# Two-layer gated attention with a mixture of experts: the first stage's parameter loads on ScalarE's DMA queue, and its weights split in pieces

## The chip, the cores and the metric

One core of a Trainium2 chip runs the whole program in one launch. The metric is the device time of one execution in microseconds (us), by its median over repeated executions. A profiled execution, with its trace, is a separate one.

The engines: TensorE (PE in the rows; its weight loads are PEld) multiplies matrices, VectorE (DVE) and ScalarE (ACT) do elementwise work, GpSimd (POOL) small elementwise work and indirect transfers, SyncE (SP) issues transfers. SP and ACT have a DMA queue each (q1 and q10 in the rows); both feed the core's 16 DMA engines.

## The reference, cut to what matters

```python
x = x + tanh(g_xattn[0]) * cross_attention(layernorm(x), ctx)      # layer 0, the stage that changes
x = x + tanh(g_ffn[0]) * moe(layernorm(x))                         # 32 experts, 4 per row
x = x + tanh(g_xattn[1]) * attention_with_relative_bias(layernorm(x), ctx, rel)
x = x + tanh(g_ffn[1]) * (layernorm(x) @ sign(weight).T)

def cross_attention(latents, context):       # 8 batches, 256 rows of 256, 16 heads of 64
    lat = layernorm(latents) * ln_l_w + ln_l_b
    c = layernorm(context) * ln_c_w + ln_c_b
    q = lat @ Wq                              # 256 x 1024
    k, v = split(c @ Wkv)                     # 256 x 1024 each
    p = softmax(clip(q k^T / 8, -11, 11))     # per head
    return (p v) @ Wo + bo
```

The table `rel` (16 x 65) is needed in the third step only. Its band matrix is built by a detour: layer 0 writes a padded copy of each row 128 times to DRAM (scratch_rel, 16 x 128 x 511 numbers, 4088 KB), and later a skewed read makes the band of it.

## The kernel before, in words

Layer 0 is the function `xattn0`. Its engines run programs of their own and meet at semaphores only; each engine takes its instructions in the order in which the code was written. The work is staged by batch b (8 of them) and by pair of heads j (8 per batch). While batch b is in its slot, the projections of batch b + 1 are woven in between its pairs (`USES`). Batch 0 has nobody ahead of it, so its projections (`FIRST`) stand by themselves at the start: this is the prologue, and the change lies in it.

**The prologue.** SP issues the inputs of batch 0 (`load(0)`: rows of x and of the context), nine small parameter transfers (`params_loaded`: four normalisation vectors into `affine`, `bo_row`, two `gates`, `wg_rows`, `rel_in`), the three 1 MB weights Wq, Wk, Wv, `load(1)`, Wo and three shared weights. ACT and PE each wait for all nine parameters (lines 847 and 980): ACT for the tanh of the gates, PE for turning `wg_rows`; PE then waits for ACT's copy of the turned rows. DVE waits for the tanh (line 765) before its first work on the inputs. Then come the normalisations (`front`, four steps, with GpSimd's reciprocal roots between them), the turning of context and latents on PE, the scaling on ACT, and the split of each in a high and a low part (`take("ctx")`, `take("lat")`). A weight is split the same way: ACT writes a rounded copy (`w_hi`), DVE subtracts it from the original (`w_lo`). A product is then three matmuls, and the projections q0, k0, q1, ... v3 go in turns through two PSUM banks, each emptied by ACT.

**The bias table.** DVE fills `relpad` and writes the negated `rel` into it (lines 772 to 775). SP waits for that (line 578), issues the store to scratch_rel (line 579), then the inputs of batch 2 (`load(2)`), then waits for the store to end, and issues 40 zero stores and `load(3)`.

**Slot 0.** At pair j, PE multiplies the scores of pair j + 2, then the values of pair j, then a projection of the next batch. The values of pair j wait for DVE's `clip` of its probabilities. DVE's order in slot 0 is clip 2, clip 3, clip 4, `front(2, 0)` (statistics of batch 2, which waits for `load(2)`), clip 5, and so on: lines 732 and 743.

## Time and profile before

| | us |
|---|---|
| median of 3 runs | 1123.02 |
| lowest, highest | 1122.54, 1132.97 |
| the profiled execution | 1124.2 |
| its span, first instruction to last | 1122.5 |

Busy shares of the span: PE 89% (998.5 us), DVE 54%, ACT 48%, POOL 31%; mean granted clock of TensorE 0.946. Layer 0 takes roughly the first 480 us, the experts the next 275, the second attention layer the rest. PE's busy digit is low in the very first of the page's 40 slices (28 us each) and at two or three boundaries of stages. The profiled execution is 1.2 us above the median.

Read the page by stage: PE's share is an average, and only a stretch in which PE idles can give time back; whether a stretch is shortened for good depends on who waits next.

### The profile page before, as it was taken

To read this page: it belongs to the slowest core of one execution; us is meant where nothing else is said; L and a number is where in the kernel's file an instruction comes from. 1 tells how busy PE (TensorE), PEld (TensorE's weight loads), DVE (VectorE), ACT (ScalarE), POOL (GpSimd) and SP (SyncE) were. 2 spreads that over 40 slices of the span, in tenths; PEclk is the share of its full clock that TensorE was granted. 3 is DMA by queue.
4 is the path that set the end of the run, shared out by engine and by line. 5 is a ranking of instruction groups with operands and counts; after the bars stand their busy time and mean duration, and the time that the engine had idled before them with its cause. 6 is when DMAs were issued, how large, how long until landed. Compare 5 with 4: busy or idle time off the path is not lost. (4 is left out here: it accounts for less than half of the span.)

```text
span 1122.5 us, 20924 instructions
## 1 busy us (share of the span) xinstructions
PE 998.5 (89%) x6998; PEld 776.7 (69%) x6998; DVE 602.5 (54%) x1782; ACT 536.4 (48%) x1019; POOL 344.5 (31%) x365
## 2 busy tenths in 40 slices
PE   1999999999999978788999999984599899899985
PEld 1766767676767745545899999974467677677764
DVE  4324263635454443467555555541367777766663
ACT  3544343443434232011566556641377677657762
POOL 1010003030303031413344444436765533621000
PEclk9999999999999998599999999995699999989997
DMA  7995000010001010162577777632211101100000
GB/s 235 103 267 199 1 20 33 25 53 6 34 5 39 1 38 6 63 224 66 178 216 211 217 209 210 207 115 61 72 39 39 55 22 51 42 19 19 0 10 19
DMA packets 79901, 96.24 MB, mean 86 GB/s; under 512 B 9024, under 2 KB 69872, under 8 KB 79840
## 3 DMA queue, kind: packets, MB, share of 16 engines
q1 hardware_dynamic: 62432, 68.60, 21.8%
q0 software_dynamic: 6144, 16.34, 4.6%
q10 hardware_dynamic: 11264, 10.49, 2.7%
q8 instruction: 38, 0.62, 0.2%
q14 instruction: 23, 0.19, 0.1%
HBM read 60.21 MB, written 35.64 MB: 85 GB/s over the span
## 5 line engine op out<-in xcount | busy, mean ns | idle before, releaser
L1894 ACT ACTIVATE area<-area,c_max_neg 128x256 f32<-128x256 f32 x256 | 116.5, 508 | 42.7 <-DVE c_max_neg L1821 41.3
L1821 DVE CUSTOM_DVE_ANT_0 area<-c_scores,rel_bias 128x256 f32<-128x256 f32 x256 | 97.6, 418 | 66.8 <-PE c_scores L2021 47.2
L823 ACT ACTIVATE a_probs<-a_scores 128x1024 f32<-128x1024 f32 x64 | 65.5, 1025 | 137.6 <-PE a_sums L962 137.1
L683 DVE TENSOR_SCALAR a_probs<-a_probs 128x1024 f32<-128x1024 f32 x64 | 44.4, 694 | 114.3 <-ACT a_probs L823 114.2
L2030 PE MATMUL c_turn<-ident,area 128*128 128x128 f32 x512 | 87.2, 295 | 5.9 <-ACT area L1894 5.0
L1428 PE MATMUL m_h<-m_xeT_hi,m_w_hi 128*128 128x320 f32 x256 | 80.0, 313 | 3.7 <-DVE m_xeT_lo L1288 3.7
L1161 POOL TENSOR_TENSOR m_w_lo<-m_w,m_w_hi 128x512 fp32r<-128x512 f32 x32 | 41.5, 1297 | 129.3 <-ACT m_w_hi L1315 127.8
L2030 PEld LDWEIGHTS c_turn<-ident,area 128*128 128x128 f32 x512 | 56.1, 145 | 35.1 <-issue 16.5
L1429 PE MATMUL m_h<-m_xeT_lo,m_w_hi 128*128 128x320 f32 x256 | 79.7, 311 | 0.0
L1430 PE MATMUL m_h<-m_xeT_hi,m_w_lo 128*128 128x320 f32 x256 | 79.7, 311 | 0.0
L366 POOL DMA_INDIRECT scratch_xe<-area,r_send_index x64 | 65.9, 1030 | 41.6 <-DVE r_send_index L334 24.2
L943 PE MATMUL a_scores<-a_qT,a_kT 64*128 64x256 f32 x512 | 73.8, 406 | 0.3 <-ACT a_probs L823 0.3
L957 PE MATMUL a_pv<-a_probs,a_v 128*64 128x256 f32 x512 | 72.1, 404 | 1.1 <-ACT a_oT_late L828 0.6
L2021 PE MATMUL c_scores<-c_kS,c_qS 64*128 64x256 f32 x256 | 66.0, 342 | 4.3 <-DVE c_max_neg L1821 3.6
L1652 POOL DMA_INDIRECT area<-scratch_oe,c_index_now x64 | 61.6, 963 | 23.7 <-issue 17.1
L354 POOL TENSOR_TENSOR area<-area,eps 128x2 f32<-128x2 f32 x8 | 1.9, 240 | 189.9 <-DVE area L247 180.8
L1906 ACT COPY c_pT<-c_turn 128x512 f32<-128x512 f32 x88 | 51.7, 589 | 15.9 <-PE c_turn L2030 15.6
L609 POOL TENSOR_TENSOR a_var_eps<-a_moments,eps 128x4 f32<-128x4 f32 (+1 forms) x16 | 3.6, 224 | 181.4 <-DVE a_moments L655 161.9
L1428 PE MATMUL m_out<-m_w_hi,m_e_gated_hi 128*128 128x256 f32 (+1 forms) x192 | 56.9, 296 | 0.6 <-DVE m_e_gated_lo L1292 0.6
L2021 PEld LDWEIGHTS c_scores<-c_kS,c_qS 64*128 64x128 f32 x256 | 39.3, 194 | 24.5 <-issue 12.3
L943 PEld LDWEIGHTS a_scores<-a_qT,a_kT 64*128 64x128 f32 x512 | 46.1, 188 | 11.7 <-issue 3.9
L957 PEld LDWEIGHTS a_pv<-a_probs,a_v 128*64 128x64 f32 x512 | 32.2, 140 | 31.6 <-issue 22.4
(289 smaller groups left out, 2741.3 us busy)
## 6 DMA issues: line engine op xcount, KB each, us to landing
m_w<-in_L_ffn_w SPq DMA_DIRECT2D x96, 256.0 KB, 4.0
scratch_xe<-a_zeros SPq DMA_DIRECT2D x40, 256.0 KB, 3.4
m_xe<-scratch_xe SPq DMA_DIRECT2D x32, 256.0 KB, 2.6
scratch_oe<-m_oe ACTq DMA_DIRECT2D x32, 256.0 KB, 4.4
scratch_rel<-a_prep SPq DMA_DIRECT2D x1, 4088.0 KB, 43.2
rel_bias<-scratch_rel SPq DMA_DIRECT2D x1, 3072.0 KB, 12.6
x_all<-in_x SPq DMA_DIRECT2D x8, 256.0 KB, 3.3
a_cin<-in_ctx SPq DMA_DIRECT2D x8, 256.0 KB, 3.6
```

Of the source, the lines that this page charges most:

```text
L366: self.nc.gpsimd.indirect_dma_start(out=scratch_xe, out_offset=bass.IndirectOffsetOnAxis(ap=self.send_index[p][:, t, k:k + 1], axis=0), in ...
L823: nc.scalar.activation(probs[:, g % 2], ps_scores[:, g % 2], ACT.Exp, scale=SC).then_inc(exp_ready, 1)
L943: ins = nc.tensor.matmul(ps_scores[:, j % 2, h, t, :], qkT["k"][p][rows, j, t * P:(t + 1) * P], qkT["q"][p][rows, j, :], start=True, stop= ...
L957: nc.tensor.matmul(pair_o[h * D0:(h + 1) * D0, :], v_heads[b % 2][:, t, 2 * j + h, :], probs[:, j % 2, h, t, :], start=(t == 0), stop=(t = ...
L1428: nc.tensor.matmul(out, a[0], b[0], start=first, stop=False)
L1429: nc.tensor.matmul(out, a[0], b[1], start=False, stop=False)
L1430: return nc.tensor.matmul(out, a[1], b[0], start=False, stop=last)
L1652: nc.gpsimd.indirect_dma_start(out=rows[:, t, k, :], out_offset=None, in_=scratch_oe, in_offset=bass.IndirectOffsetOnAxis(ap=index_now[:, ...
L1821: nc.vector.tensor_tensor_reduce(s_neg[:, h % 2, t, :], ps_scores[:, h % 2, t, :], rel_bias[:, h, (1 - t) * P:(1 - t) * P + S], 1.0, 3.0e3 ...
L1894: nc.scalar.activation(probs[:, h % 2, t, :], s_neg[:, h % 2, t, :], ACT.Exp, bias=max_neg[:, h % 2, t:t + 1], scale=-1.0).then_inc(probs_ ...
L2021: ins = nc.tensor.matmul(ps_scores[:, h % 2, t, :], stacked["q"][p][at, m, t * P:(t + 1) * P], stacked["k"][p][at, m, :], start=True, stop ...
L2030: ins = nc.tensor.transpose(ps_turn[:, h % 2, tk, tq * P:(tq + 1) * P], probs[:, h % 2, tq, tk * P:(tk + 1) * P], ident[:])
```

## The change

The nine parameter transfers go from SP's queue to ACT's, as ACT's first instructions. On SP the three weights follow `load(0)` directly, in the order Wk, Wv, Wq. The projections of batch 0 come in the order k0 to k3, v0 to v3, q0 to q3. The split of the weights is cut in ten column pieces (`W_PARTS`: four of k, two of v, four of q), and both halves of the split are woven between the other prologue work of ACT and of DVE; PE waits for the piece that a projection needs. DVE no longer waits for the gates before batch 0's statistics; `bo_g` and the filling of `relpad` now come behind the last piece. In `front`, for every batch, the context's rows are normalised in step 1, ahead of the latents, and no longer in step 2.

```diff
-        FIRST = ("ctx", "lat", "q0", "k0", "q1", "k1", "q2", "k2", "q3", "k3", "v0", "v1", "v2", "v3")
+        FIRST = ("ctx", "lat", "k0", "k1", "k2", "k3", "v0", "v1", "v2", "v3", "q0", "q1", "q2", "q3")
+
+        QUARTER = INNER // 4
+        W_PARTS = [(1, i * QUARTER, QUARTER) for i in range(4)] + [(2, i * 2 * QUARTER, 2 * QUARTER) for i in range(2)] + \
+                  [(0, i * QUARTER, QUARTER) for i in range(4)]
...
             load(0)
-            for i, v in enumerate((ln_l_w, ln_l_b, ln_c_w, ln_c_b)):
-                sp.dma_start(affine[:, i, :], v.rearrange("(c p) -> p c", p=P), allow_slow_non_contiguous=True).then_inc(params_loaded, 16)
-            sp.dma_start(bo_row, bo.partition_broadcast(P)).then_inc(params_loaded, 16)
-            for i, v in enumerate((g_xattn, g_ffn)):
-                sp.dma_start(gates[:, 2 * i:2 * i + 2], v.partition_broadcast(P)).then_inc(params_loaded, 16)
-            sp.dma_start(wg_rows, wg).then_inc(params_loaded, 16)
-            sp.dma_start(rel_in[:], rel).then_inc(params_loaded, 16)
-            for n, w in enumerate((Wq, Wkv[:, 0:INNER], Wkv[:, INNER:2 * INNER])):
+            for n, w in ((1, Wkv[:, 0:INNER]), (2, Wkv[:, INNER:2 * INNER]), (0, Wq)):
                 sp.dma_start(w_rows[n], w.rearrange("(c p) n -> p c n", p=P)).then_inc(w_loaded[n], 16)
...
                 elif step == 1:
                     dve.wait_ge(rstd_ready, 2 * b + 1)
                     dve.wait_ge(ready["lat"], b)
+                    dve.wait_ge(ready["ctx"], b)
+                    for t in range(T):
+                        nc.vector.tensor_scalar(cn[:, t, :], cin[p][:, t, :], moments[:, T + t, 0:1], rstd[:, T + t:T + t + 1],
+                                                ALU.subtract, ALU.mult).then_inc(cn_ready, 1)
...
                     own.wait()
-                    dve.wait_ge(ready["ctx"], b)
-                    for t in range(T):
-                        nc.vector.tensor_scalar(cn[:, t, :], cin[p][:, t, :], moments[:, T + t, 0:1], rstd[:, T + t:T + t + 1],
-                                                ALU.subtract, ALU.mult).then_inc(cn_ready, 1)
...
+            def low_weights(i):
+                n, at, size = W_PARTS[i]
+                dve.wait_ge(w_hi, i + 1)
+                nc.vector.tensor_tensor(w2[n][1][:, :, at:at + size], w_rows[n][:, :, at:at + size], w2[n][0][:, :, at:at + size].bitcast(F32),
+                                        ALU.subtract).then_inc(w_lo, 1)
+
+            for step in range(3):
+                front(0, step)
+            low_weights(0)
+            take("ctx", 0)
+            front(0, 3)
+            low_weights(1)
+            low_weights(2)
+            take("lat", 0)
+            for i in range(3, len(W_PARTS)):
+                low_weights(i)
             dve.wait_ge(gates_ready, 1)
             nc.vector.tensor_scalar(bo_g[:], bo_row, tgates[:, 0:1], None, ALU.mult).then_inc(tables_ready, 1)
             dve.wait_ge(tables_ready, 5)
-            for step in range(4):
-                front(0, step)
-            take("ctx", 0)
-            take("lat", 0)
             nc.vector.memset(relpad, 0.0).then_inc(relpad_steps, 1)
...
-            for n in range(3):
-                dve.wait_ge(w_hi, n + 1)
-                nc.vector.tensor_tensor(w2[n][1][:], w_rows[n], w2[n][0][:].bitcast(F32), ALU.subtract).then_inc(w_lo, 1)
...
+            act.dma_start(wg_rows, wg).then_inc(params_loaded, 16)
+            for i, v in enumerate((g_xattn, g_ffn)):
+                act.dma_start(gates[:, 2 * i:2 * i + 2], v.partition_broadcast(P)).then_inc(params_loaded, 16)
+            for i, v in enumerate((ln_l_w, ln_l_b, ln_c_w, ln_c_b)):
+                act.dma_start(affine[:, i, :], v.rearrange("(c p) -> p c", p=P), allow_slow_non_contiguous=True).then_inc(params_loaded, 16)
+            act.dma_start(bo_row, bo.partition_broadcast(P)).then_inc(params_loaded, 16)
+            act.dma_start(rel_in[:], rel).then_inc(params_loaded, 16)
+
+            def high_weights(i):
+                n, at, size = W_PARTS[i]
+                act.wait_ge(w_loaded[n], 16)
+                nc.scalar.copy(w2[n][0][:, :, at:at + size], w_rows[n][:, :, at:at + size]).then_inc(w_hi, 1)
+
             act.wait_ge(params_loaded, 16 * 9)
             nc.scalar.activation(tgates[:], gates[:], ACT.Tanh).then_inc(gates_ready, 1)
             act.wait_ge(wg_turned, 1)
             nc.scalar.copy(router.wgT, ps_work[:, 1, 0:C * E].rearrange("p (c e) -> p c e", c=C)).then_inc(router.wgT_ready, 1)
+            high_weights(0)
+            high_weights(1)
             take("ctx", 0)
+            high_weights(2)
+            high_weights(3)
             take("lat", 0)
-            for n in range(3):
-                act.wait_ge(w_loaded[n], 16)
-                nc.scalar.copy(w2[n][0][:], w_rows[n]).then_inc(w_hi, 1)
-            for name in FIRST[2:]:
+
+            for n, name in enumerate(FIRST[2:]):
                 take(name, 0)
+                if n + 4 < len(W_PARTS):
+                    high_weights(n + 4)
...
-                        pe.wait_ge(w_lo, {"q": 1, "k": 2}[name[0]])
+                        pe.wait_ge(w_lo, {"k": 0, "q": 6}[name[0]] + int(name[1]) + 1)
...
-                        pe.wait_ge(w_lo, 3)
+                        pe.wait_ge(w_lo, 4 + half + 1)
```

**VectorE, end of the prologue.** The names: `a_w*_lo` is a weight's low part, `a_prep<-a_rel_in` the last write into `relpad`, `a_bo_g` the scaled output bias; the statistics behind it (`BN_STATS`) are batch 1's. Before:

```order
L677 TENSOR_SCALAR a_xn<-a_xn,a_moments,a_rstd 128x256 x2
L693 TENSOR_TENSOR a_ctxT_lo<-a_turned,a_ctxT_hi 128x512
L693 TENSOR_TENSOR a_latT_lo<-a_turned,a_latT_hi 128x512
L772 MEMSET a_prep 16x511
L775 TENSOR_SCALAR a_prep<-a_rel_in 16x65
L778 TENSOR_TENSOR a_wq_lo<-a_qT,a_wq_hi 128x2048
L778 TENSOR_TENSOR a_wk_lo<-a_probs,a_wk_hi 128x2048
L778 TENSOR_TENSOR a_wv_lo<-a_v,a_wv_hi 128x2048
L652 BN_STATS a_stats<-x_all 128x6 x2
```

The same place in the changed kernel:

```order
L767 TENSOR_TENSOR a_wk_lo<-a_probs,a_wk_hi 128x2x256
L690 TENSOR_TENSOR a_ctxT_lo<-a_turned,a_ctxT_hi 128x512
L674 TENSOR_SCALAR a_xn<-a_xn,a_moments,a_rstd 128x256 x2
L767 TENSOR_TENSOR a_wk_lo<-a_probs,a_wk_hi 128x2x256 x2
L690 TENSOR_TENSOR a_latT_lo<-a_turned,a_latT_hi 128x512
L767 TENSOR_TENSOR a_wk_lo<-a_probs,a_wk_hi 128x2x256
L767 TENSOR_TENSOR a_wv_lo<-a_v,a_wv_hi 128x2x512 x2
L767 TENSOR_TENSOR a_wq_lo<-a_qT,a_wq_hi 128x2x256 x4
L781 TENSOR_SCALAR a_bo_g<-a_prep,tgates 128x256
L783 MEMSET a_prep 16x511
L787 TENSOR_SCALAR a_prep<-a_rel_in 16x65
L649 BN_STATS a_stats<-x_all 128x6 x2
```

The two writes of `relpad` stood ahead of all the weights' low parts and now stand behind all ten pieces; the latents' second normalisation (`a_xn<-a_xn`) went behind the context's low part.

**ScalarE, from the turned context on.** `a_turned` is the scaled context or latents, `a_w*_hi` a weight's rounded copy, `a_kT` and `a_v` the emptied projections. Changed kernel:

```order
L867 CAST a_wk_hi<-a_probs 128x2x256 x2
L810 ACTIVATE a_turned<-a_work,a_affine 128x256 x2
L814 CAST a_ctxT_hi<-a_turned 128x512
L867 CAST a_wk_hi<-a_probs 128x2x256 x2
L810 ACTIVATE a_turned<-a_work,a_affine 128x256 x2
L814 CAST a_latT_hi<-a_turned 128x512
L818 COPY a_kT<-a_work 128x512
L867 CAST a_wv_hi<-a_v 128x2x512
L818 COPY a_kT<-a_work 128x512
L867 CAST a_wv_hi<-a_v 128x2x512
L818 COPY a_kT<-a_work 128x512
L867 CAST a_wq_hi<-a_qT 128x2x256
```

Before, three copies of 128x2048 stood between the latents and the first emptied projection; now one piece follows each emptied projection, and the tenth stands behind the sixth, v1.

**SyncE, the first transfers.** Changed kernel, with `area<-in_L_ffn_sw` the shared weights:

```order
L565 DMA x_all<-in_x 128x2x256
L566 DMA a_cin<-in_ctx 128x2x256
L570 DMA a_probs<-in_L_xattn_Wkv 128x2x1024
L570 DMA a_v<-in_L_xattn_Wkv 128x2x1024
L570 DMA a_qT<-in_L_xattn_Wq 128x2x1024
L565 DMA x_all<-in_x 128x2x256
L566 DMA a_cin<-in_ctx 128x2x256
L572 DMA a_wo<-in_L_xattn_Wo 128x8x256
L574 DMA area<-in_L_ffn_sw 128x2x256 x3
L576 DMA scratch_rel<-a_prep 2048x1x511
L565 DMA x_all<-in_x 128x2x256
L566 DMA a_cin<-in_ctx 128x2x256
```

Nine rows left the place behind the second; the store to scratch_rel still stands ahead of batch 2's inputs.

## Rows read from the trace of the kernel before

**Rows 1.** Stretches: us, busy by engine (instructions), granted clock, DMA share, GB/s.

```profile
0.00:30.00 30.00, 6.66 (x32) 5.84 (x33) 14.81 (x30) 10.96 (x13) 4.32 (x17) 1.00 0.77 226
...
120.00:160.00 40.00, 39.21 (x298) 27.94 (x294) 18.89 (x54) 17.55 (x31) 2.28 (x6) 1.00 0.05 14
```

**Rows 2.** Timeline, parameters: start, us, engine line operation [idle before, ended by].

```profile
0.79 0.45 SPq L561 DMA_DIRECT2D x_all<-in_x  x1
...
5.77 0.42 SPq L571 DMA_DIRECT2D a_rel_in<-in_L_xattn_rel  x1
...
9.86 0.20 ACT L848 ACTIVATE tgates<-gates 128x4 f32<-128x4 f32 x1 [7.78 <-DMA a_rel_in<-in_L_xattn_rel]
...
10.40 0.21 ACT L850 COPY area<-a_work 128x64 f32<-128x64 f32 x1 [0.34 <-PE a_work L982]
```

**Rows 3.** Timeline, from the turning of the context to its low part.

```profile
16.18 1.09 PE L881 MATMUL a_work<-ident,a_cn 128*128 128x128 f32 x4 [5.82 <-DVE a_cn L669]
...
17.28 0.73 DVE L677 TENSOR_SCALAR a_xn<-a_xn,a_moments,a_rstd 128x256 f32<-128x256 f32 x2 [1.09 <-POOL a_rstd L611]
...
18.16 1.09 PE L881 MATMUL a_work<-ident,a_xn 128*128 128x128 f32 x4 [0.90 <-DVE a_xn L677]
...
19.10 0.69 DVE L693 TENSOR_TENSOR a_ctxT_lo<-a_turned,a_ctxT_hi 128x512 fp32r<-128x512 f32 x1 [1.08 <-ACT a_ctxT_hi L805]
```

**Rows 4.** Timeline, weights split, first projections, and the sixth one emptied.

```profile
25.68 2.29 DVE L778 TENSOR_TENSOR a_wk_lo<-a_probs,a_wk_hi 128x2048 fp32r<-128x2048 f32 x1
...
25.91 0.55 PE L867 MATMUL a_work<-a_latT_hi,a_wq_hi 128*128 128x256 f32 x1 [6.66 <-DVE a_wq_lo L778]
...
29.41 0.28 PE L868 MATMUL a_work<-a_ctxT_lo,a_wk_hi 128*128 128x256 f32 x1
...
36.20 0.59 ACT L809 COPY a_kT<-a_work 128x512 f32<-128x512 f32 x1 [0.83 <-PE a_work L869]
```

**Rows 5.** Timeline, the scaled bias, the padded table and its store.

```profile
10.10 0.35 DVE L766 TENSOR_SCALAR a_bo_g<-a_prep,tgates 128x256 f32<-128x256 f32 x1 [6.94 <-ACT tgates L848]
...
22.41 0.48 DVE L772 MEMSET a_prep<- 16x511 f32 x1
22.93 0.18 DVE L775 TENSOR_SCALAR a_prep<-a_rel_in 16x65 f32<-16x65 f32 x1
23.14 0.71 SPq L579 DMA_DIRECT2D scratch_rel<-a_prep  x1
```

**Rows 6.** DMA issues: tensor, queue, count, KB each, us from issue to landing.

```profile
scratch_rel<-a_prep SPq DMA_DIRECT2D x1, 4088.0 KB, 43.2
```

**Rows 7.** Timeline, slot 0: batch 2's statistics, clips 5 and 6, values of pair 5.

```profile
67.39 0.75 DVE L652 BATCH_NORM_STATS2 a_stats<-x_all 128x6 f32<-128x256 f32 x2 [5.71 <-DMA a_cin<-in_ctx]
...
69.13 1.42 DVE L683 TENSOR_SCALAR a_probs<-a_probs 128x1024 f32<-128x1024 f32 x2
...
70.94 1.08 PE L957 MATMUL a_pv<-a_probs,a_v 128*64 128x256 f32 x8
```

**Rows 8.** PE's first work after its longest gap in layer 0.

```profile
420.95 2.04 PE L911 MATMUL a_work<-a_rinv_parts,a_pick 16*128 16x256 f32 x8 [7.31 <-DVE a_rinv_parts L700]
```

**Rows 9.** Stretches after that gap (columns as in rows 1).

```profile
421.00:422.00 1.00, 1.00 (x5) 1.00 (x6) 0.00 (x0) 0.00 (x0) 0.00 (x0) 0.50 0.00 0
...
428.00:429.00 1.00, 1.00 (x9) 0.27 (x10) 0.00 (x0) 0.00 (x0) 0.00 (x0) 0.66 0.00 0
```

**Rows 10.** The page's DMA issues: ACT's stores while SP's queue loads.

```profile
scratch_oe<-m_oe ACTq DMA_DIRECT2D x32, 256.0 KB, 4.4
```

**Rows 11.** The last of these stores, 751 to 757 us, with no load beside it.

```profile
scratch_oe<-m_oe ACTq DMA_DIRECT2D x1, 256.0 KB, 2.1
```

**Rows 12.** Stretches of the prologue (columns as in rows 1).

```profile
4.00:6.00 2.00, 0.00 (x0) 0.00 (x0) 0.00 (x0) 0.00 (x0) 0.00 (x0) 1.00 0.36 47
...
8.00:10.00 2.00, 0.03 (x1) 0.06 (x1) 0.00 (x0) 0.14 (x1) 0.00 (x0) 1.00 0.65 158
...
22.00:24.00 2.00, 0.00 (x0) 0.00 (x0) 1.56 (x4) 2.00 (x2) 0.00 (x0) 1.00 0.82 260
```

More of the change, by code:

```diff
@@ L764, in _ @@
             nc.vector.memset(ones_at[:, STRIP - 1:STRIP], 1.0).then_inc(tables_ready, 1)
+            dve.wait_ge(tables_ready, 4)
+            def low_weights(i):
[13 more added lines that the diff above has]
+                low_weights(i)
             dve.wait_ge(gates_ready, 1)
@@ L767, in _ @@
             dve.wait_ge(tables_ready, 5)
-            for step in range(4):
-                front(0, step)
-            take("ctx", 0)
-            take("lat", 0)
             nc.vector.memset(relpad, 0.0).then_inc(relpad_steps, 1)
+            dve.wait_ge(params_loaded, 16 * 9)
             dve.wait_ge(relpad_steps, 1)
@@ L895, in use @@
                     pe.wait_ge(front_lo, 2 * b + 1)
+                    t, half = divmod(int(name[1]), 2)
                     if b == 0:
-                        pe.wait_ge(w_lo, 3)
-                    t, half = divmod(int(name[1]), 2)
+                        pe.wait_ge(w_lo, 4 + half + 1)
                     for c in range(C):
```

## The prediction, made before the changed kernel was run

> **What bounds the kernel now.** I read the stretches first, then the timeline of the prologue, then the DMA issues, and last the timeline of slot 0. In the stretches the reader is to see that PE is busy for 6.7 of the first 30 us, and for 39.2 of 40 us later in layer 0 [rows 1]. So the start of the prologue is the one place in layer 0 where a change of order can win; after it, PE sets the pace, and a shift of PE's work at the end of slot 0 is carried to the end of the program.
>
> The timeline shows what PE waits for. The ninth parameter is issued at 5.77 and lands at 9.86, where ACT starts; ACT's copy of the turned rows ends at 10.61 [rows 2]. The context is turned at 16.18, and its low part is done at 19.79 [rows 3]. The first projection starts at 25.91, behind the low part of the whole Wq [rows 4].
>
> Two more things are to be seen, and they decide. The store to scratch_rel is issued at 23.14, right behind the padded table [rows 5], and lands 43.2 us later [rows 6]; the inputs of batch 2 stand behind it in SP's queue. In slot 0 DVE waits 5.71 us for just these inputs and starts at 67.39; its clips 5 and 6 follow at 69.13, the first of them done at 69.84; PE's values of pair 5, which need clip 5, start at 70.94 [rows 7]. PE is hardly held up there: the wait is covered but for some 0.9 us of slack (70.94 - 69.84, less 0.15 for the signal, as from the end of DVE's xn at 18.01 to PE at 18.16 [rows 3]). Whatever sends scratch_rel off later by more than that 0.9 us holds PE, however early PE has come.
>
> **The change, part by part.**
>
> *Parameters on ACT's queue.* SP issues one transfer per 0.5 us (ten steps from 0.79 to 5.77 [rows 2]). ACT issues its nine from the start; the ninth goes out after eight steps, at 4.8. Without neighbours it would land the 4.1 us later that it takes now: at 8.9. But the weights, issued some 4.5 us earlier (nine issues), now run beside it. From above: everything else in SP's queue kept the DMA engines busy from the stretch at 8 to the stretch at 22 (some 15 us), and batch 0's inputs are over by 4 [rows 12]; a parameter that came last of all would land at 19. The nearest row for two queues at once is ACT's store of 256 KB: 4.4 us beside loads, 2.1 alone [rows 10, 11]. So I stretch the landing: 4.8 + 4.1 x 4.4 / 2.1 = **13.4**, between the ends 8.9 and 19. ACT's table load comes in that time and costs nothing. The Trainium skill, "DMA: Bandwidth & Descriptors" (Issuing engines are not separate DMA queues), says that transfers begun on several engines run on the same 16 DMA engines and save only the time to issue them, which speaks against this part of the change: by it the parameters would hardly land before the present 9.9, and the sum below would be +8.3 at the least. Stores at 4.4 beside loads and 2.1 alone agree with it.
>
> *Start of the projections.* The copy of the turned rows ends 0.75 after the last parameter [rows 2], so PE turns the context at 13.4 + 0.85 = 14.2; batch 0's statistics no longer wait for the gates and are done by then. From turning to low part 3.61 (16.18 to 19.79): 17.9. Two pieces of Wk are rounded by ACT in the 1.1 us in which PE turns, and one is subtracted by DVE while ACT scales, so they are covered. The latents' second normalisation now stands behind the context's low part: 0.88 from its start to PE (17.28 to 18.16), 1.09 of turning [rows 3]: PE starts k0 at **19.8**, not 25.91. That is 6.1 us gained. The remaining pieces cost nothing: a projection takes 12 x 0.12 = 1.4 us, and ACT's copy and piece take 0.6 + 0.6 (1.0 for a half of Wv), DVE's piece 0.6 to 1.1.
>
> *The padded table.* DVE writes it last now. The tenth piece stands behind the sixth projection's copy on ACT. That copy starts 10.29 after the first projection and takes 0.59 [rows 4]; the piece's rounding 0.6 (a copy of that width), its low part 2.29 / 4 = 0.6 [rows 4], then the scaled bias 0.35, the memset 0.48, the table 0.18 [rows 5], and 0.2 for signals: 13.3. The store goes out at 19.8 + 13.3 = **33.1, or 10.0 later than before**. It passes no other transfer in SP's queue, so batch 2's inputs, the 40 zero stores and batch 3's inputs all move with it.
>
> *Slot 0.* DVE restarts 44.25 after the issue, clip 5 ends 46.7 after it: 79.8. PE's values of pair 5 start at 80.0, against 70.94: **9.1 later**. PE itself would have come there 45.0 after its first projection, at 64.8, so it stands idle for some 15 us. The 6.1 us gained are in that wait, and nothing of them is left.
>
> *PE's clock after the wait.* After its 7.31 us gap up to 420.95 [rows 8], the granted clock was 0.50 (1.2 of 2.4 GHz) and rose only in the stretch 428 to 429 [rows 9]: 7.4 us at half speed, 3.7 us lost. At the start of the projections 16 matmuls took from 25.91 to 29.41 (0.22 each), and the 56 after them up to the sixth copy at 36.20 (0.12 each) [rows 4]: some 1.6 us lost. The gap of 15 us is longer than both, so it isn't free; I take the middle, **2.6**, with ends 1.6 and 3.7. The cold start of the projections is paid before and after alike.
>
> *The rest.* The context's normalisation ahead of the latents' moves 0.73 us of DVE from one pair's time to the one before, for batches whose inputs aren't urgent: nothing, covered by DVE's waits for the exponentials. GpSimd's order is the same.
>
> **Sum.** +9.1 + 2.6 = +11.7 us. In short: change = (landing of the last parameter) - 4.2 + (clock). On the profiled span 1122.5 that is 1134.2; that execution took 1124.2, 1.2 above the median; on the median of 1123.0 it is **1135**. I take a difference under 1% (11.2 us) as one that a measurement of this kernel can't tell from no change, so the forecast lies at that edge: slower, just about tellable. With both ends: +8.9 - 4.2 + 1.6 = +6.3 (1129) and +19 - 4.2 + 3.7 = +18.5 (1141.5).
>
> **The rivals.**
>
> *Late parameters.* The 4-byte and 8-byte packets of the parameters take turns with the weights' long ones and land at 15 to 19: 1136.5 to 1141. For it: the stretch from 4 to 6, the parameters' own, moved only 47 GB/s [rows 12], so the small ones are slow even alone. Against: two of the nine are issued ahead of any weight's data. The Trainium skill, the same page (Queues, rings and completion order), has each DMA engine drain a packet of one queue before it turns to the next, and by it this rival would be the case; in this trace two queues show only as the 4.4 against 2.1. Chance 0.20.
>
> *Early parameters.* The small transfers slip between the long ones and land at 8.9 to 11; the sum is then +6 to +9: 1129 to 1132. For it: they are few bytes. Chance 0.27. My own case, landing at 11 to 15, 1132 to 1136.5, has 0.42.
>
> *No wait (the other side).* Batch 2's inputs don't stay behind the store, and PE keeps what it gained: 6.1 us, 1117. It decides at one point: clip 5 must be done when PE arrives, so the inputs must have landed by about 62, 3 us ahead of PE at 64.8. For that the store would have to be issued at 18 or land in 29 us, not 43.2. Against: the order in SP's queue is unchanged, and the 43.2 us were at steady pace with the DMA engines almost to themselves. Even with the parameters at 8.9 it would be 10.6 us, under 1%. Chance 0.06.
>
> *The change doesn't start PE earlier*, because the last parameter lands after 19 or a weight comes late. Then the store is late too, and the time is over 1141. Chance 0.05.
>
> **Chances and range.** Slower by over 1% needs +11.2, that is parameters after 12.8 at a clock loss of 2.6: somewhat over half of my case (0.25), the late rival and the last one: 0.50. Within 1%: the early rival, the rest of my case, and the rival without a wait: 0.47. Faster by over 1%: 0.03. The range runs from the early end to the late end, 1128.5 to 1141; outside it are the rival without a wait and the last one.
>
> **What the changed profile would show.** Right: the row of the tanh at 11 to 15; the first Wk projection some 6.5 us behind it and before 22; the store to scratch_rel issued about 13 us behind that projection, at 30 to 36; DVE's wait for `a_cin` in slot 0 at about 20 us, not 5.7; PE idle for about 15 us before the values of pair 5, with a granted clock of 0.50 behind it. Wrong: a store that is issued at 25 or earlier, or lands in much under 40 us; no gap of PE in slot 0; or a gap that is given back in a later stage, which would show as stretches of layer 0 in which PE before was not 98% busy.

## The result, and the profile after

| | before | after |
|---|---|---|
| median of 6 runs, us | 1123.11 | 1139.38 |
| lowest, highest | 1122.54, 1132.97 | 1135.98, 1145.41 |
| profiled execution, its span | 1124.2, 1122.5 | 1141.34, 1139.6 |

The ratio of the runs is 1.0097, with a 95% interval from 1.0057 to 1.0137: slower by some 11 us, between 6 and 15. The medians lie 16.3 apart (a quotient of 1.0145), the two profiled spans 17.1, both just above that interval. How the ratio weighs the executions is not recorded; but the six of the kernel before lie at the fast end of its scatter: 98 more, run beside the experiments in four groups, have medians from 1123.4 to 1129.1. Executions scatter by several microseconds, so places and sizes are read from the traces, one of each kernel, and the ratio only says that they add up to a loss.

**The start is faster.** The stretches of the changed kernel (us, busy by engine, granted clock, DMA share, GB/s):

```profile
0.00:30.00 30.00, 8.71 (x57) 8.23 (x58) 11.78 (x30) 10.93 (x19) 4.32 (x17) 1.00 0.62 207
120.00:160.00 40.00, 39.70 (x284) 29.31 (x282) 13.31 (x37) 14.11 (x25) 3.27 (x6) 1.00 0.01 1
```

TensorE (the first of the busy columns) has 8.71 us in the first 30, against 6.66 [rows 1]; the steady stretch is as full as it was. But the gain is less than it could be, and the timeline of the issues and of ACT says why:

```profile
1.81 0.47 SPq L570 DMA_DIRECT2D a_probs<-in_L_xattn_Wkv  x1
...
3.39 1.61 ACTq L860 DMA_DIRECT2D a_affine<-in_L_xattn_ln_c_w  x1
5.03 1.36 ACTq L860 DMA_DIRECT2D a_affine<-in_L_xattn_ln_c_b  x1
...
7.28 1.25 ACTq L862 DMA_DIRECT2D a_rel_in<-in_L_xattn_rel  x1
...
17.56 0.21 ACT L870 ACTIVATE tgates<-gates 128x4 f32<-128x4 f32 x1 [7.72 <-DMA a_rel_in<-in_L_xattn_rel]
```

The last parameter is issued at 7.28, not 5.77, and the tanh starts at 17.56, against 9.86 [rows 2]. The DMA queues in the single microsecond from 12 to 13 (packets, MB, time of the packets as a share of the 16 engines' time; q1 is SP's, q10 ACT's):

```profile
q1 hardware_dynamic: 102, 0.41, 99.5%
q10 hardware_dynamic: 102, 0.00, 5.7%
```

Each queue moved 102 packets, the weights' of 4 KB and the parameters' of 4 bytes: one small packet for one long one. In each microsecond from 8 to 16 the two counts lie within some 20% of each other, and from 17 on q10 has none left.

From there to the store, with the names of [rows 4, 5]:

```profile
23.54 0.56 PE L893 MATMUL a_work<-a_ctxT_hi,a_wk_hi 128*128 128x256 f32 x1
...
33.17 0.59 ACT L823 COPY a_v<-a_work 128x512 f32<-128x512 f32 x1 [0.29 <-PE a_work L895]
...
36.02 0.18 DVE L787 TENSOR_SCALAR a_prep<-a_rel_in 16x65 f32<-16x65 f32 x1
36.23 0.70 SPq L576 DMA_DIRECT2D scratch_rel<-a_prep  x1
```

The first projection is 2.4 us earlier than before (25.91), the store to scratch_rel 13.1 later (23.14). It lands 42.8 us after its issue, as before [rows 6]. Then slot 0, and PE's first work after its longest gap in layer 0 (columns as in the timelines):

```profile
82.02 0.75 DVE L649 BATCH_NORM_STATS2 a_stats<-x_all 128x6 f32<-128x256 f32 x2 [23.29 <-DMA a_cin<-in_ctx]
...
83.75 1.27 DVE L680 TENSOR_SCALAR a_probs<-a_probs 128x1024 f32<-128x1024 f32 x2
...
84.47 1.98 PE L983 MATMUL a_pv<-a_probs,a_v 128*64 128x256 f32 x8 [15.73 <-DVE a_probs L680]
...
437.28 2.04 PE L937 MATMUL a_work<-a_rinv_parts,a_pick 16*128 16x256 f32 x8 [7.32 <-DVE a_rinv_parts L697]
```

VectorE waits 23.29 us for batch 2's inputs, not 5.71 [rows 7]; TensorE idles 15.73 us and starts the values of pair 5 at 84.47, 13.5 later than before. Behind the gap its clock:

```profile
70.00:72.00 2.00, 0.00 (x0) 0.00 (x0) 0.00 (x0) 0.00 (x0) 0.00 (x0) 0.50 0.91 101
88.00:90.00 2.00, 2.00 (x11) 2.00 (x10) 1.36 (x4) 0.88 (x2) 0.00 (x0) 0.50 1.02 382
90.00:92.00 2.00, 2.00 (x16) 1.25 (x17) 0.63 (x2) 0.58 (x1) 0.00 (x0) 0.90 1.02 385
```

The granted clock, third from the right, is 0.50 (1.2 of 2.4 GHz) until 90. The values of pair 6 follow at 91.37, 16.2 later than before (75.21), so 2.6 us went there. After it nothing is lost or given back: the last row of the timeline above stands at 437.28 against 420.95 [rows 8], 16.3 later. I call it the **milestone**; it lies ahead of the end of layer 0 and of the two later stages, whose lengths vary from one execution to the next. Up to it the two traces tell where the 16.3 us arise: 13.5 at pair 5, 2.6 more by pair 6.

### The profile page after: what moved, and what is told of

Same layout as the page of the kernel before. It is cut to its first block and busy times, and to the rows that moved or that the text cites. A ratio compares the mean times of both kernels' runs of the same rounds, so it can differ in the third digit from the quotient of the medians.

```text
span 1139.6 us, 20931 instructions
## 1 busy us (share of the span) xinstructions
PE 1001.4 (88%) x6998; PEld 779.3 (68%) x6998; DVE 602.9 (53%) x1789; ACT 537.0 (47%) x1026; POOL 344.1 (30%) x365
## 5 line engine op out<-in xcount | busy, mean ns | idle before, releaser
L832 ACT ACTIVATE a_probs<-a_scores 128x1024 f32<-128x1024 f32 x64 | 65.5, 1025 | 155.3 <-PE a_sums L988 154.8
L1678 POOL DMA_INDIRECT area<-scratch_oe,c_index_now x64 | 61.6, 962 | 23.7 <-issue 17.1
L969 PEld LDWEIGHTS a_scores<-a_qT,a_kT 64*128 64x128 f32 x512 | 46.4, 188 | 12.1 <-issue 4.3
## 6 DMA issues: line engine op xcount, KB each, us to landing
scratch_rel<-a_prep SPq DMA_DIRECT2D x1, 4088.0 KB, 42.8
```

Of the source, the lines that this page charges most:

```text
L832: nc.scalar.activation(probs[:, g % 2], ps_scores[:, g % 2], ACT.Exp, scale=SC).then_inc(exp_ready, 1)
L969: ins = nc.tensor.matmul(ps_scores[:, j % 2, h, t, :], qkT["k"][p][rows, j, t * P:(t + 1) * P], qkT["q"][p][rows, j, :], start=True, stop= ...
L1678: nc.gpsimd.indirect_dma_start(out=rows[:, t, k, :], out_offset=None, in_=scratch_oe, in_offset=bass.IndirectOffsetOnAxis(ap=index_now[:, ...
```

## The experiments

Theory: the loss is the late store, which holds back batch 2's inputs; the parameters' lateness makes it larger. Rivals: the second queue, or the slower prologue, is the loss by itself. Times of the profiled executions in us; a ratio is to the kernel before, run on the same chip.

| kernel | tanh | first projection | store issued | values of pair 5 | milestone | span | ratio, 95% interval |
|---|---|---|---|---|---|---|---|
| before | 9.86 | 25.91 | 23.14 | 70.94 | 420.95 | 1122.5 | |
| changed | 17.56 | 23.54 | 36.23 | 84.47 | 437.28 | 1139.6 | 1.0097 (1.0057 to 1.0137) |
| 1 changed, table early | 17.95 | 23.92 | 18.16 | 69.05 | 419.25 | 1121.2 | 0.9970 (0.9939 to 1.0002) |
| 2 before, table late | 8.85 | 24.91 | 29.94 | 78.03 | 429.94 | 1134.6 | 1.0085 (1.0053 to 1.0116) |
| 3 changed, parameters on SP | 8.76 | 18.16 | 30.87 | 79.09 | 431.93 | 1133.5 | 1.0091 (1.0060 to 1.0122) |
| 4 changed, inputs before store | 17.63 | 23.60 | 36.73 | 68.75 | 428.45 | 1130.5 | 1.0064 (1.0033 to 1.0095) |
| 5 before, parameters on ACT | 16.46 | 32.51 | 29.74 | 78.37 | 428.82 | 1142.2 | 1.0068 (1.0035 to 1.0101) |
| 6 changed, weights held | 7.69 | 19.29 | 32.92 | 81.20 | 432.85 | 1132.1 | 1.0072 (1.0040 to 1.0103) |
| 7 edits of 1, 3 and 4 | 8.70 | 18.12 | 19.56 | 66.95 | 418.50 | 1122.2 | 1.0011 (0.9982 to 1.0041) |
| 8 and context first | 8.73 | 15.87 | 19.48 | 67.66 | 419.52 | 1120.2 | 0.9975 (0.9949 to 1.0000) |
| 9 as 8, store in pieces | 8.57 | 16.32 | 19.94 | 61.05 | 413.42 | 1113.9 | 0.9902 (0.9866 to 0.9938) |
| 10 as 8, store ahead of Wo | 8.75 | 15.80 | 10.97 | 62.81 | 414.43 | 1118.2 | 0.9893 (0.9856 to 0.9931) |
| 11 as 9, batch 3 ahead of zeros | 8.69 | 16.31 | 19.94 | 60.78 | 410.94 | 1114.7 | 0.9922 (0.9887 to 0.9958) |

Of the ratios, those of the changed kernel and of experiments 2 to 6 lie clear above 1, those of 9 to 11 clear below; 1, 7 and 8 can't be told from the kernel before. Among the changed kernel and 2 to 6 the intervals overlap, so what each part costs is read from the times in the traces, one execution each.

### 1. The table early, all else as changed

```diff
             for step in range(3):
                 front(0, step)
+            nc.vector.memset(relpad, 0.0).then_inc(relpad_steps, 1)
+            ...   # the scaled rel, as it stood behind the last piece
             low_weights(0)
```

> The changed kernel, with only the padded table (memset and scaled rel) moved ahead of the first low part of a weight on VectorE. My theory (the loss is the late store to scratch_rel, which keeps batch 2's inputs behind it): the store goes out at 18 to 19 instead of 36.2, VectorE waits under 2 us for the inputs in slot 0, TensorE has no gap there and no stretch at a granted clock of 0.50 behind it, and keeps the 2.4 us that its first projection is earlier than in the kernel before (23.5 against 25.9): about 1121, some 18 us under the changed kernel. Rival (the loss lies in the slower prologue itself, the weights in pieces or the second queue): the store's place gives back little, 1135 to 1139.

```profile
18.16 0.71 SPq L576 DMA_DIRECT2D scratch_rel<-a_prep  x1
...
62.69 0.76 DVE L649 BATCH_NORM_STATS2 a_stats<-x_all 128x6 f32<-128x256 f32 x2 [2.90 <-DMA a_cin<-in_ctx]
```

(Timeline; no row of TensorE has a wait there.) The span is 1121.2, 18.4 under the changed kernel, and the milestone 1.7 ahead of the kernel before, about the 2.0 us by which the first projection is earlier. With two small VectorE instructions moved, none of the loss is left; the rival, that the second queue or the slower prologue is the loss by itself, falls. How much of the store's lateness the parameters made is for experiments 3 and 5.

### 2. The kernel before, with only its table late

```diff
-            nc.vector.memset(relpad, 0.0) ...
             for n in range(3):
                 ...
                 nc.vector.tensor_tensor(w2[n][1][:], ...)
+            nc.vector.memset(relpad, 0.0) ...
```

> The kernel before, with only the padded table moved behind the low parts of the three weights, nothing else of the change. My theory: the store goes out at about 30 instead of 23.1, the values of pair 5 start at 76.5 to 78 instead of 70.9, and TensorE's clock falls behind that gap for some 2 us more: 1128 to 1132 in all, 5 to 9 over the kernel before. Rival (the store's place is harmless, the parameters' queue is what costs): 1123, no change.

The order of the table alone, without second queue or pieces, makes the kernel before slower by 0.85%, and its milestone 9.0 us later. The span, 12.1 over, is more than expected: the last stage, from the issue of its context rows to the end, took 370.6 us here and 366.9 before, with 20 us of it at a clock of 0.83 where the kernel before had 1.00. And one thing was not foreseen:

```profile
74.72 1.77 PE L943 MATMUL a_scores<-a_qT,a_kT 64*128 64x256 f32 x8 [4.66 <-issue]
75.58 0.75 DVE L652 BATCH_NORM_STATS2 a_stats<-x_all 128x6 f32<-128x256 f32 x2 [13.77 <-DMA a_cin<-in_ctx]
78.03 1.98 PE L957 MATMUL a_pv<-a_probs,a_v 128*64 128x256 f32 x8 [1.53 <-DVE a_probs L683]
```

TensorE stood 4.66 us in the scores of pair 7 with nothing that the trace shows behind it. It did not delay the values of pair 5 here: after it TensorE still waited 1.53 us for clip 5, which came late with batch 2's inputs. Experiments 7 to 10 take the stop up.

### 3. The parameters back on SP's queue

```diff
             load(0)
+            sp.dma_start(wg_rows, wg) ...          # and the eight others
             for n, w in ((1, Wkv[:, 0:INNER]), ...
...
-            act.dma_start(wg_rows, wg) ...
```

> The changed kernel, with only the nine parameter transfers put back on SP's queue behind batch 0's inputs, ahead of the weights. My theory: the tanh starts at about 10 instead of 17.6, the first projection at 18, the store at 30 to 31, the values of pair 5 at 79 instead of 84.5, TensorE still has a gap and a low clock behind it: about 1134, 5 us under the changed kernel and 11 over the kernel before. Rival (the second queue alone is the loss): the time falls to the kernel before's 1123 or under it, 1115 to 1123.

The numbers came as expected (the tanh 1.2 us earlier), the span of 1133.5 included. In the traces the parameters' queue costs 5.4 us in the first projection, in the store and at the milestone alike; the late table costs the rest, also with the parameters at 8.8. The ratios of the two kernels, 1.0091 and 1.0097, don't tell them apart.

### 4. Batch 2's inputs ahead of the store

```diff
+            sp.wait_ge(cn_ready, T)
+            sp.wait_ge(xn_ready, T)
+            load(2)
             sp.wait_ge(relpad_steps, 2)
             sp.dma_start(scratch_rel, ...)
```

> The changed kernel, with only batch 2's inputs issued ahead of SP's wait for the padded table, so that they no longer stand behind the store; the store goes out as late as in the changed kernel. My theory: no wait for inputs and no gap of TensorE in slot 0, 1120 to 1126 (batch 3's inputs still stand behind the store and land at about 109, up to 7 us after they are wanted, part of it covered). Rival (the late store costs by what it does to the DMA engines, or the prologue's pieces cost): 1135 to 1139, as the changed kernel.

```profile
111.69 0.75 DVE L652 BATCH_NORM_STATS2 a_stats<-x_all 128x6 f32<-128x256 f32 x2 [9.08 <-DMA a_cin<-in_ctx]
```

```profile
114.13 0.58 PE L896 MATMUL a_work<-a_latT_hi,a_wq_hi 128*128 128x256 f32 x1 [7.80 <-DVE a_oT L705]
```

Neither expectation held. Slot 0 doesn't wait any more (values of pair 5 at 68.75), so what costs is what stands behind the store, not the store itself. But batch 3's inputs, behind store and zero stores, are late in turn. I had hoped for cover: of VectorE's 9.08 us TensorE felt 7.80, and after that its clock stood at 0.50 up to 118. The loss moved on by one slot.

### 5. The kernel before, with its parameters on ACT's queue

```diff
-            for i, v in enumerate((ln_l_w, ...)):  sp.dma_start(affine...)     # and the others
...
+            for i, v in enumerate((ln_l_w, ...)):  act.dma_start(affine...)    # ahead of ACT's wait for them
             act.wait_ge(params_loaded, 16 * 9)
```

> The kernel before, with only the nine parameter transfers moved to ACT's queue; the weights follow the inputs directly on SP, in the order of the kernel before, and the table and the store stay where they were in VectorE's and SP's order. My theory: the weights' packets take turns with the parameters', the tanh starts at about 17.5 instead of 9.9, and everything behind it, the store too (31), comes 7 to 8 us later; TensorE and the inputs shift alike, so there is no gap before the values of pair 5: 1129 to 1132. Rival (the second queue costs nothing, and what hurts is the order of the splits and the table alone): 1123 or below.

```profile
16.46 0.20 ACT L848 ACTIVATE tgates<-gates 128x4 f32<-128x4 f32 x1 [8.57 <-DMA a_rel_in<-in_L_xattn_rel]
```

The tanh comes at 16.46, and everything behind it 6.6 to 7.9 us later, without a gap: the price of the second queue by itself, some 7 us. The ratio gives 7.6 us; the profiled execution is longer by 19.7, of which 7.9 are there at the milestone. The rest came behind it (3.8 to the end of layer 0, 4.4 in the experts, 3.6 in the last stage), where the two programs are the same, and is not in the ratio; its cause was not looked for.

### 6. The weights held until the parameters are in

```diff
             load(0)
+            sp.wait_ge(params_loaded, 16 * 9)
             for n, w in ((1, Wkv[:, 0:INNER]), ...
```

> The changed kernel, with SP waiting for the nine parameters (still on ACT's queue) before it issues the weights. My theory (the parameters were late because the weights' packets took turns with theirs): the tanh starts at 8.5 to 10 instead of 17.6, the nine issues on ACT take about 0.5 us each instead of up to 1.6; the weights then start at about 9.5, the first projection at 18.5 to 20, the store at 31 to 33, the values of pair 5 at 79 to 81: 1133 to 1136. Rival (ACT's queue or its issues are slow by themselves): the tanh still at 13 or later, 1138 or more.

```profile
3.33 0.49 ACTq L861 DMA_DIRECT2D a_affine<-in_L_xattn_ln_c_w  x1
...
7.69 0.20 ACT L871 ACTIVATE tgates<-gates 128x4 f32<-128x4 f32 x1 [1.04 <-DMA a_rel_in<-in_L_xattn_rel]
```

Same queue, same nine transfers: 0.49 us an issue and the tanh at 7.69, 10 us earlier, once no weight runs beside them. It was the company, not ACT's queue. The span of 1132.1 lies 1 us under the expected range, and the late table still costs.

### 7. Three edits at once

Parameters on SP, the table early, batch 2's inputs ahead of the store.

> The changed kernel with the parameters back on SP's queue ahead of the weights, the padded table ahead of the weights' low parts, and batch 2's inputs ahead of the store. My theory: the first projection starts at 18.1 instead of 25.9, the store goes out at about 17, nothing waits in slots 0 and 1 (batch 3's inputs land at 88 to 91, wanted at about 97), and the 7.7 us are kept: about 1115, 0.7% under the kernel before. Rival (an earlier prologue is given back later in layer 0, whatever the store does): 1120 to 1125.

The first projection is 7.8 us early as expected, the milestone only 2.5 ahead of the kernel before, the time not under it. So the gain is lost in between, on TensorE's weight loads of pair 7's scores:

```profile
62.52 0.18 PEld L971 LDWEIGHTS a_scores<-a_qT,a_kT 64*128 64x128 f32 x1
...
65.88 0.74 PEld L971 LDWEIGHTS a_scores<-a_qT,a_kT 64*128 64x128 f32 x7 [3.18 <-issue]
```

One of eight loads is done at 62.52, the other seven 3.2 us later. In the code every wait for a semaphore stands ahead of such a group, none inside.

### 8. The context ahead of the first weight piece

```diff
-            high_weights(0)
-            high_weights(1)
             take("ctx", 0)
+            high_weights(0)
+            high_weights(1)
+            take("lat", 0)
             high_weights(2)
             high_weights(3)
-            take("lat", 0)
```

(VectorE's `low_weights(0)` moves behind its `take("ctx", 0)` likewise.)

> As the version with all three edits (parameters on SP, table early, batch 2's inputs ahead of the store), and besides ACT scales the context before it rounds the first pieces of Wk, and the latents before the third piece, with VectorE's order to match: ACT no longer stands behind Wk's landing (13.1) with the context's work still to do. My theory: the first projection starts at 14.5 to 16, the first emptied one comes some 3.7 us earlier than in the version with three edits, and slots 0 and 1 still don't wait: about 1111, 1% under the kernel before. Rival (the weights' landings or ACT's total work set the pace of the projections): 1114 to 1115, no better than three edits.

The first projection starts at 15.87, and the time doesn't follow: TensorE comes to the same group 1.9 us earlier and leaves it at the same time. The weight loads, and by themselves the DMA queues from 63 to 64 (packets, MB, share; q8 is a queue that moves instructions):

```profile
60.64 0.18 PEld L971 LDWEIGHTS a_scores<-a_qT,a_kT 64*128 64x128 f32 x1
65.65 1.36 PEld L971 LDWEIGHTS a_scores<-a_qT,a_kT 64*128 64x128 f32 x7 [4.82 <-issue]
```

```profile
q1 hardware_dynamic: 17, 0.02, 8.1%
q8 instruction: 1, 0.02, 6.6%
```

In this microsecond 17 of the store's last 18 packets run and one code transfer of 16 KB is made, and TensorE goes on some 2 us later. In experiments 2 and 7 such a transfer is there too, at 72 and 63, again as the store ends and ahead of the restart. That put a second theory next to the first: TensorE had run out of instructions, and its next ones stood behind the store.

### 9. The store in eight pieces, two under way

```diff
-            sp.dma_start(scratch_rel, relpad...).then_inc(rel_stored, 16)
+            for i in range(8):
+                if i >= 2:
+                    sp.wait_ge(rel_pieces[i % 2], 16 * (i // 2))
+                sp.dma_start(scratch_rel[:, 16 * i:16 * i + 16, :], ...).then_inc(rel_pieces[i % 2], 16)
```

> As the version before it (context first), with the store to scratch_rel cut in eight pieces of 511 KB, never more than two of them under way. There TensorE stopped in the middle of pair 7's scores, from 60.8 to 65.7, with no semaphore behind the stop, and went on after a code transfer (16 KB, the instruction queue q8) that ran at 63, when the store had drained. My theory: a code transfer has to get past what the store has queued on its DMA engine; with two pieces queued it gets through in some 10 us instead of over 20, TensorE doesn't stop, its clock stays at 1.00, and the 9.2 us by which it reaches pair 7's scores earlier than in the kernel before (60.6 against 69.9) are kept: about 1113, 0.8% under the kernel before. Rival (the stop is another wait that has nothing to do with the store): the stop stays at 60.8 to 65.7, 1120.

```profile
59.98 0.74 PEld L976 LDWEIGHTS a_scores<-a_qT,a_kT 64*128 64x128 f32 x8
64.25 0.74 PEld L976 LDWEIGHTS a_scores<-a_qT,a_kT 64*128 64x128 f32 x8
```

All eight loads run in one go, and the values of pair 5 start 9.9 us earlier than in the kernel before. The stop is gone, though the store moves the same bytes and SP finds it landed at 64.7, hardly earlier than in experiment 8 (65.5). What changed is how much of it stands in the queues at once. The code transfers moved with it: the second one after 30 us, which ran at 63 in experiment 8, runs at 48 here:

```profile
q1 hardware_dynamic: 64, 0.10, 92.8%
q8 instruction: 1, 0.02, 5.8%
```

(Queues from 48 to 49.) At 0.9902 this is the first version whose interval lies wholly below 1. Of the 9.9 us, 2.4 are lost again in slot 1, where VectorE waits 2.36 us for batch 3's inputs.

### 10. The store ahead of Wo and the shared weights

Its issue and batch 2's inputs move up behind `load(1)`; the store is whole.

> As the version with the context first, with the store to scratch_rel issued ahead of Wo and the three shared weights, right behind batch 1's inputs, and batch 2's inputs behind it. My theory: the store goes out at about 11 and has drained at 55 to 58, so the code transfer runs before TensorE reaches pair 7's scores at 60.6 and there is no stop, or one under 1 us; batch 2's inputs land at 57 to 60, clip 5 is done at about 62, where TensorE wants it: 1112 to 1115. Rival (the stop has nothing to do with the store): it stays at 60.8 to 65.7, 1120. Other rival (batch 2's inputs behind the store hold the values of pair 5): a gap there instead, 1117 to 1122.

```profile
60.77 1.14 PE L971 MATMUL a_scores<-a_qT,a_kT 64*128 64x256 f32 x8 [1.37 <-issue]
62.81 1.97 PE L985 MATMUL a_pv<-a_probs,a_v 128*64 128x256 f32 x8 [0.89 <-DVE a_probs L690]
```

The store has landed at 58.5, a code transfer runs at 58, and the stop shrinks from 4.9 to 1.37 us, a little more than I had allowed: it goes with the store's end, which speaks for the second theory once more. The clock still falls behind these two short gaps. The span, 1118.2, is 3 us over the expected range: the experts took 278.4 us here, 275.5 in the kernel before. The ratio agrees with that of experiment 9.

### 11. Batch 3's inputs ahead of the zero stores

```diff
+            sp.wait_ge(cn_ready, T * 2)
+            sp.wait_ge(xn_ready, T * 2)
+            load(3)
             for b in range(B):
-                if b and b + 2 < B:
+                if b >= 2 and b + 2 < B:
```

> As the version with the store in pieces, with batch 3's inputs issued right behind the last piece, ahead of the 40 zero stores. There VectorE waited 2.36 us for these inputs in slot 1 (they landed behind the zero stores, at 97.3), TensorE 1.1 us after it, and the granted clock fell to 0.50 for some 4 us behind that; what was 9.9 us ahead of the kernel before at pair 7's scores was 7.5 ahead at the last batch's reciprocals. My theory: the inputs land by 66, that wait and the low clock go, the reciprocals come at about 411 instead of 413.4 (9.5 to 10 ahead of the kernel before's 420.95): 1111 to 1112, 1% or a little more under the kernel before. Rival (the 2.4 us are lost elsewhere): the reciprocals stay at 413 to 414, 1114.

```profile
410.94 2.04 PE L947 MATMUL a_work<-a_rinv_parts,a_pick 16*128 16x256 f32 x8 [7.31 <-DVE a_rinv_parts L714]
```

The milestone is where it was expected, 10.0 us ahead of the kernel before, and from the first projection up to 110 us no wait of TensorE is over 0.5 us. The span doesn't show it: the last stage took 369.9 us here, 365.4 in experiment 9. By the ratios, whose intervals overlap, experiments 9 to 11 can't be told apart: each is 0.8 to 1.1% faster than the kernel before, and none was shown better than another.

## Why the prediction was right, and which of its terms were off

The predicted 1135 lay 4.4 us under the median, which falls inside the range. How near the number came is partly luck: by the ratio the loss is 10.9 us, beside the 11.7 forecast, but the two traces have 16.3 at the milestone, 4.6 more, nearly all of it by one term. Whether the loss is over 1%, where I drew the line for the chances, the interval leaves open. The mechanism is the one that was forecast, step for step: parameters, first projection, table, store, batch 2's inputs, clip 5, a gap of TensorE that swallows the earlier start, and a low clock behind it. Experiments 1 and 2 show the store's place as the cause from both sides, by taking the lateness away and by adding it alone; experiment 4 shows that it acts through the inputs behind the store.

- **Parameters on ACT's queue: mis-sized.** I stretched the landing by the ratio of two store rows, to 13.4; it was 17.6. Of my cases that is "late parameters", to which I gave 0.20. The rows [rows 10, 11] were 256 KB stores beside loads; the parameters are a thousand 4-byte packets and some others, and by the counts about one of them went for each 4 KB packet. Experiment 6 shows the company as the cause. The Trainium skill, "DMA: Bandwidth & Descriptors" (Queues, rings and completion order), has an engine go round between queues at packet boundaries; the equal counts of 102 and 102 agree with it, and it pointed to the case that came. How many it takes from a queue at a turn they don't show. The sentence against this part of the change (Issuing engines are not separate DMA queues) also agrees: the parameters did not land before the 9.9 of the kernel before, and the tanh came 7.7 us later than with SP's queue.
- **Start of the projections: right.** 6.4 us behind the tanh was forecast, 6.0 measured; that it was 23.5 and not 19.8 is the first term again.
- **The table: right.** 13.3 us from first projection to store, 12.7 measured.
- **Slot 0: nearly right.** From the store's issue to the values of pair 5, 46.9 forecast, 48.2 measured. The inputs were in use 45.8 after the issue, not 44.25: they came 3.0 us behind the store's end, not 1.0. So +9.1 became +13.5: 4.2 more by the parameters, 0.4 less to the first projection, 0.6 less to the store, 1.3 more here. The idle time was forecast at 15 and was 15.73.
- **The clock: right.** 2.6 forecast, the middle between two rows; 2.63 measured (13.53 late at pair 5, 16.16 at pair 6). That the middle was met so closely is luck; no row pointed to it.
- **The other side.** "No wait" was to decide by inputs landed at 62, for which the store had to go out at 18. Experiment 1 sent it out at 18.16: the inputs were in use at 62.7 and TensorE's wait was gone. That bears the condition out, but not its edge, since TensorE came to pair 5 only at 69 there.
- **Not foreseen:** that TensorE can stop, by the second theory for its own instructions, while the store drains. The kernel before comes to pair 7's scores at 69.9, after a code transfer at 66, and does not stop. The changed kernel stops there for 0.61 us, after a code transfer at 65, which the 15.73 us behind it hide; experiments 3 and 6 stop at the same place for 0.55 and 0.82. With the store whole it bounded what an earlier start brought: 7.8 and 10 us of lead in experiments 7 and 8 came down to 2.5 and 1.4.

```profile
67.61 1.14 PE L969 MATMUL a_scores<-a_qT,a_kT 64*128 64x256 f32 x8 [0.61 <-issue]
```

## What to carry to other kernels

Before moving an early step, look for the long transfer that it releases: here two VectorE instructions of 0.7 us decided when 4 MB entered a queue in which the next inputs stood, and that outweighed everything gained in front. The small, scattered transfers were cheap alone and dear beside large ones; send such transfers ahead of the large ones in one queue, or wait for them, rather than next to them on a second queue. For the long store two ways helped, and neither was shown better: cutting it in pieces with few under way and the next stage's inputs ahead of it, or issuing it much earlier.

## What the runs showed of the hardware that was not expected

- **The packets of two queues went through about one for one** (102 and 102 in one microsecond). Beside 4 KB packets, 1 KB parameter vectors of 4-byte packets took 10.0 to 12.2 us to land (2.2 to 2.7 in the kernel before, ahead of the weights on one queue; 3.3 to 3.6 in experiment 6, on ACT's queue without the weights), and ACT's issues took up to 1.61 us instead of 0.49.
- **TensorE can stop, with no semaphore behind it, while a long store drains.** Behind one 4 MB store it stood 3.2 to 4.9 us in the middle of a group (experiments 2, 7 and 8); with the same store in pieces, not at all. That its code was what it stood for is inferred, from the place of the stop, the 16 KB code transfer ahead of each restart and the two edits that removed or shortened it (experiments 9 and 10). Nor does a store always hold such a transfer up to its end: in the changed kernel one ran at 65, amid a store from 36 to 79, and the stop was 0.61 us. What sets how long it is held stays open. The Trainium skill, "Runtime: NRT & Kernel Launch" (Instruction fetch mechanics), has the sequencer fetch blocks of 16 KB by a DMA queue of its own, mostly hidden. The size agrees with the rows; if the stop is such a fetch, it was not hidden here, with a long store in the way.
- **The length of the last stage varies** from 365.2 to 370.6 us over the 13 traces, whose programs are the same there. It goes with the granted clock: the four longest (experiments 2, 5, 7 and 11, 369.6 to 370.6) have a mean of 0.87 over it, the others 0.88 or 0.89. Why the clock differs stays open; the spread is as large as the effects of the last experiments, which is why their traces were compared at the milestone.
